# Attention and mixture-of-experts layer: a later weights load, later rounding, reads of one expert number per tile, and a one-pass combining

## The diff under test

Four things change. The second weights (w2, b2) are loaded behind batch 2's parts, no longer ahead of batch 1's. The rounding of q and k for later batches moves from slot 3 to slot 4 (ScalarE) and from slot 3 to slot 5 (VectorE). TensorE reads one expert number for each tile, two tiles ahead, where it read four for every four tiles; the first four reads move into the last batch's last slot. At the end the two results of a token lie next to each other in HBM and are combined in one VectorE pass, y0 + e^(delta) y1, with the division by the weights' sum left to the layer norm, whose eps is multiplied by the square of that sum; e^(delta) is made during the tiles, the groups are five (2, 4, 4, 4 and 2 tiles), their loads come from two queues, the root is ScalarE's, and all but the first group's final addition are VectorE's.

```diff
-    GROUP = 4
-    NG = NT // GROUP
+    GROUPS = [(0, 2), (2, 6), (6, 10), (10, 14), (14, 16)]
+    NG = len(GROUPS)
+    BY_POOL = 1
...
-            sp.dma_start(w2_sb[0:HP, :, :, :], w2.rearrange("e (c p) d -> p e c d", p=HP)).then_inc(w2_here, 16)
-            sp.dma_start(w2_sb[HP:HP + 1, :, 0, :], b2.rearrange("(a e) d -> a e d", a=1)).then_inc(w2_here, 16)
             sp.wait_ge(pads_done, 2)
             sp.dma_start(xs[DUMMY:ROWS, :], pad_rows[:, :]).then_inc(dummy_here, 16)
             for b in range(1, NB):
                 send_parts(b)
                 load_parts(b)
+                if b == 2:
+                    sp.dma_start(w2_sb[0:HP, :, :, :], w2.rearrange("e (c p) d -> p e c d", p=HP)).then_inc(w2_here, 16)
+                    sp.dma_start(w2_sb[HP:HP + 1, :, 0, :], b2.rearrange("(a e) d -> a e d", a=1)).then_inc(w2_here, 16)
...
+            for g in range(0, NG, 2):
+                lo, hi = GROUPS[g]
+                sp.dma_start(y_in[:, lo:hi, :, :], ys[256 * lo:256 * hi, :].rearrange("(t p k) d -> p t k d", p=128, k=2))\
+                    .then_inc(y_here[g], 16)
...
+            def load_expert(table, first, at):
+                _, some = nc.values_load_multi_w_load_instructions(table[0:1, 0, at:at + 1], engines=[mybir.EngineType.PE],
+                                                                   min_val=0, max_val=E - 1)
+                experts[first + at] = some[0]
...
                     if s == NB - 1:
+                        pe.wait_ge(table_a_ready, 1)
+                        for i in range(4):
+                            load_expert(table_a, 0, i)
                         pe.wait_ge(exp_done, 2 * (PAIRS * NB - 2))
...
-            load_experts(table_a, 0, 0)
             pe.wait_ge(exp_done, NU * NB)
             last_b = NB - 1
             for i in range(TILES + 2):
-                if i % 4 == 2 and i + 2 < FIRST:
-                    load_experts(table_a, 0, i + 2)
+                if 2 <= i and 4 <= i + 2 < FIRST:
+                    load_expert(table_a, 0, i + 2)
                 if i == FIRST - 2:
                     pe.wait_ge(table_b_ready, 1)
-                if i >= FIRST - 2 and (i + 2 - FIRST) % 4 == 0 and i + 2 < TILES:
-                    load_experts(table_b, FIRST, i + 2 - FIRST)
+                if FIRST <= i + 2 < TILES:
+                    load_expert(table_b, FIRST, i + 2 - FIRST)
...
-                if p == 3 and s >= 1 and s + 2 < NB:
+                if p == 4 and s >= 1 and s + 2 < NB:
                     round_qk(s + 2)
...
-                if p == 3 and s >= 1 and s + 2 < NB:
+                if p == 5 and s >= 1 and s + 2 < NB:
                     rest_of_qk(s + 2)
...
-            def weight_first(g):
-                act.wait_ge(y_here[g], 32)
...
-                for t in range(GROUP * g, GROUP * (g + 1)):
-                    last = nc.scalar.activation(y_mix[:, t, :], y_in[:, 0, t, :], ACT.Copy, scale=w_top[:, 0, t:t + 1])
...
+            def root_moe(g):
+                act.wait_ge(moe_var, g + 1)
+                at = slice(*GROUPS[g])
+                nc.scalar.activation(std[:, at], var_eps["moe"][:, at], ACT.Sqrt).then_inc(moe_std, 1)
...
+            def combine(g):
+
+                dve.wait_ge(y_here[g], 16)
+                for t in range(*GROUPS[g]):
+                    last = nc.vector.scalar_tensor_tensor(moe[:, t, :], y_in[:, t, 1, :], e_delta[:, t:t + 1],
+                                                          y_in[:, t, 0, :], ALU.mult, ALU.add)
                 last.then_inc(moe_ready, 1)
...
+            def add_moe(g):
+                dve.wait_ge(moe_n_ready, g + 1)
+                at = slice(*GROUPS[g])
+                nc.vector.tensor_tensor(out_sb[:, at, :], moe_n[:, at, :], x1_all[:, at, :], ALU.add).then_inc(out_ready[g], 1)
+
             for g in range(NG):
-                mix(g)
+                combine(g)
                 if g >= 1:
                     shifts(g - 1)
+                moe_stats(g)
+                if g - 1 >= BY_POOL:
+                    add_moe(g - 1)
             shifts(NG - 1)
+            add_moe(NG - 1)
```

More of the change, by code:

```diff
@@ L36, in sandwich_layer @@
     NOWHERE = 2 * TOK
-    FILLS = 10
+    FILLS = 11
+    E_BASE = 2.718281828459045
     KEEP = D - 1
-    GROUP = 4
-    NG = NT // GROUP
+    GROUPS = [(0, 2), (2, 6), (6, 10), (10, 14), (14, 16)]
+    NG = len(GROUPS)
+    BY_POOL = 1
     TILES = 2 * TOK // 128 + E - 1
@@ L168, in sandwich_layer @@
         den = sb("den", [128, NT])
[L169 to L172, removed]
+        e_base = sb("e_base", [128, NT])
+        eps_u = sb("eps_u", [128, NT])
+        std = sb("std", [128, NT])
+        y_in = sb("y_in", [128, NT, 2, D])
+        moe = sb("moe", [128, NT, D])
         moe_n = sb("moe_n", [128, NT, D])
@@ L286, in sandwich_layer @@
         w_step = sem("w_step")
-        w_ready = sem("w_ready")
         y_here = [sem(f"y_here{g}") for g in range(NG)]
-        mix_ready = sem("mix_ready")
         moe_ready = sem("moe_ready")
+        moe_var = sem("moe_var")
+        moe_std = sem("moe_std")
         shift_step = sem("shift_step")
@@ L293, in sandwich_layer @@
         moe_n_ready = sem("moe_n_ready")
-        out_ready = sem("out_ready")
+        out_ready = [sem(f"out_ready{g}") for g in range(NG)]
         out_sent = sem("out_sent")
@@ L384, in _ @@
                 sp.wait_ge(y_sent[n], 16 * ((TILES - n + XBUF - 1) // XBUF))
+            for g in range(0, NG, 2):
+                lo, hi = GROUPS[g]
+                sp.dma_start(y_in[:, lo:hi, :, :], ys[256 * lo:256 * hi, :].rearrange("(t p k) d -> p t k d", p=128, k=2))\
+                    .then_inc(y_here[g], 16)
             for g in range(NG):
[L386 to L393, removed]
+                sp.wait_ge(out_ready[g], 1)
+                for b in range(GROUPS[g][0] // T, GROUPS[g][1] // T):
                     sp.dma_start(out[b].rearrange("(t p) d -> p t d", p=128), out_sb[:, T * b:T * b + T, :])\
@@ L522, in second_product @@
                 last.then_inc(y_ps, 1)
+            experts = {}
+            def load_expert(table, first, at):
+                _, some = nc.values_load_multi_w_load_instructions(table[0:1, 0, at:at + 1], engines=[mybir.EngineType.PE],
+                                                                   min_val=0, max_val=E - 1)
+                experts[first + at] = some[0]
             def slot(s, p):
@@ L747, in _ @@
                     evacuate_x2T(NB - 1)
-            act.wait_ge(delta_ready, 1)
-            nc.scalar.activation(e_delta[:, :], delta[:, :], ACT.Exp).then_inc(e_delta_ready, 1)
-            def weight_first(g):
-                act.wait_ge(y_here[g], 32)
-                if g == 0:
-                    act.wait_ge(w_ready, 1)
-                for t in range(GROUP * g, GROUP * (g + 1)):
-                    last = nc.scalar.activation(y_mix[:, t, :], y_in[:, 0, t, :], ACT.Copy, scale=w_top[:, 0, t:t + 1])
-                last.then_inc(mix_ready, 1)
+            nc.scalar.preload_act_table(ACT.Sqrt)
+            for n in range(XBUF):
+                act.wait_ge(y_sent[n], 16 * ((TILES - n + XBUF - 1) // XBUF))
+            for g in range(1, NG, 2):
+                lo, hi = GROUPS[g]
+                nc.scalar.dma_start(y_in[:, lo:hi, :, :], ys[256 * lo:256 * hi, :].rearrange("(t p k) d -> p t k d", p=128, k=2))\
+                    .then_inc(y_here[g], 16)
+            def root_moe(g):
+                act.wait_ge(moe_var, g + 1)
+                at = slice(*GROUPS[g])
+                nc.scalar.activation(std[:, at], var_eps["moe"][:, at], ACT.Sqrt).then_inc(moe_std, 1)
             def scale_moe(g):
                 act.wait_ge(shift_ready, g + 1)
-                for t in range(GROUP * g, GROUP * (g + 1)):
+                for t in range(*GROUPS[g]):
                     last = nc.scalar.activation(moe_n[:, t, :], moe[:, t, :], ACT.Identity, bias=shift[:, t:t + 1],
@@ L765, in scale_moe @@
                 last.then_inc(moe_n_ready, 1)
-            weight_first(0)
-            weight_first(1)
             for g in range(NG):
-                if g + 2 < NG:
-                    weight_first(g + 2)
+                root_moe(g)
                 scale_moe(g)
@@ L1107, in _ @@
                         .then_inc(shift_step, 1)
[L1109 to L1126, removed]
+                if i == 20:
+                    dve.wait_ge(dist_ready, 1)
+                    nc.vector.tensor_tensor(delta[:, :], dist[:, :, 1], dist[:, :, 0], ALU.subtract).then_inc(delta_ready, 1)
@@ new lines, in _ @@
+                if i == 28:
+                    dve.wait_ge(e_delta_ready, 1)
+                    nc.vector.tensor_scalar(den[:, :], e_delta[:, :], 1.0, None, ALU.add).then_inc(w_step, 1)
+                if i == 29:
+                    dve.wait_ge(w_step, 1)
+                    nc.vector.scalar_tensor_tensor(eps_u[:, :], den[:, :], EPS, den[:, :], ALU.mult, ALU.mult).then_inc(w_step, 1)
+            def combine(g):
```

(35 more changed lines are left out.)

## The program it belongs to

```python
# x: (8, 256, 128), float32
x = x + _layernorm(attention(_layernorm(x)))
x = x + _layernorm(moe(_layernorm(x)))

# attention
att = jnp.einsum('blhd,bmhd->blmh', q, k) * scale
att = jax.nn.softmax(att, axis=2)
opt = jnp.einsum('blmh,blhd->blhd', att, v).reshape(b, l, d)   # v is taken at l: the weights of a row are only summed

# mixture of experts: E = 8, the 2 farthest centroids, H = 342
dist = jnp.sqrt(jnp.maximum(d2, 1e-12))
w, sel = jax.lax.top_k(dist, K)
w = jax.nn.softmax(w, axis=1)
h = silu(xs @ Wg[e] + bg[e]) * (xs @ W1[e] + b1[e])
out = out + we[:, e:e + 1] * (h @ W2[e] + b2[e])

# layer norm
(x - m) / jnp.sqrt(v + eps)                        # eps = 1e-5
```

## Where the time went without the edit

| | us |
|---|---|
| median of 3 runs (lowest, highest) | 306.58 (305.13, 306.91) |
| the profiled execution's own time | 306.9 |
| its span in the profile | 305.1 |
| busy: TensorE, VectorE, ScalarE, GpSimd | 205.4, 191.5, 183.2, 132.0 |
| first scores of batch 1 begin | 41.66 |
| first tile's gate and up products begin | 172.45 |
| the last tile's second product begins | 271.36 |
| ScalarE's first weighting of the end begins | 280.86 |
| GpSimd's last addition begins | 297.68 |

### One profiled run, no edit

The page is one execution under the profiler, slowest core; times in us unless marked ns, Lnnn a source line. Parts: engine busy times, 40 slices in busy tenths (PEclk is TensorE's granted clock), DMA queues, the critical chain, the costliest instruction groups (busy, mean ns, idle before and its releaser), DMA issues.

```text
span 305.1 us, 4911 instructions
## 1 busy us (share of the span) xinstructions
PE 205.4 (67%) x1096; PEld 151.7 (50%) x1096; DVE 191.5 (63%) x644; ACT 183.2 (60%) x709; POOL 132.0 (43%) x163
## 2 busy tenths in 40 slices
PE   1697129777776876775773599999999999970000
PEld 1464026554544654454552377766777777750000
DVE  3278148989899898988999265663433343330960
ACT  0579437998989799898987333333433333332670
POOL 3333000444346665435455506375773333351371
PEclk9997555555575555555555599999999999995555
DMA  5884444393755133242330421232222110005522
GB/s 139 234 282 128 158 124 155 111 279 105 209 186 173 35 105 122 87 138 37 3 37 1 98 44 46 71 108 73 63 59 55 52 47 26 28 12 154 123 69 69
DMA packets 37604, 30.87 MB, mean 101 GB/s; under 512 B 9341, under 2 KB 34616, under 8 KB 37576
## 3 DMA queue, kind: packets, MB, share of 16 engines
q1 hardware_dynamic: 34982, 26.29, 31.4%
q0 software_dynamic: 2272, 4.27, 4.2%
q10 hardware_dynamic: 322, 0.00, 0.1%
HBM read 20.95 MB, written 10.05 MB: 102 GB/s over the span
## 4 chain that ended last, share of the span: by engine, by line
DVE 37%; PE 36%; SPq 11%; issue 6%; DMA 6%; ACT 1%; POOL 1%; POOLq 0%
DVE neg_max L807 18%; PE psum L503 16%; PE psum L520 8%; SPq L338 5%; PE psum L511 4%; PE psum L404 2%; PE psum L445 2%; DMA qk_parts<-parts_far 2%; PE psum L496 2%; DMA parts_far<-part_lo 2%; DVE y_mix L1125 2%; SPq L302 1%; DVE x_all L846 1%; DMA y_in<-ys 1%; DVE rows L858 1%
## 5 line engine op out<-in xcount | busy, mean ns | idle before, releaser
L662 ACT ACTIVATE psum<-psum,neg_max 128x256 f32<-128x256 f32 x256 | 116.0, 479 | 12.7 <-DVE neg_max L807 12.6
L807 DVE TENSOR_REDUCE neg_max<-psum 128x2 f32<-128x512 f32 x128 | 81.2, 682 | 20.3 <-PE psum L445 20.3
L662 ACT ACTIVATION_READ_ACCUMULATOR psum<-psum,neg_max 128x1 f32 x256 | 61.4, 240 | 0.0
L503 PE MATMUL psum<-w_gu,xtT 128*128 x156 | 54.3, 471 | 6.3 <-DVE h_sb L994 3.6
L1223 POOL DMA_INDIRECT ys<-y_rows,xt x39 | 38.0, 974 | 42.1 <-ACT y_rows L689 37.3
L445 PE MATMUL psum<-qk_parts 32*128 32x256 f32 x224 | 37.6, 484 | 25.0 <-ACT psum L662 15.3
L994 DVE TENSOR_TENSOR h_sb<-psum,silu 128x342 f32<-128x342 f32 x39 | 20.1, 515 | 54.4 <-ACT silu L684 54.4
L1175 POOL DMA_INDIRECT xs<-rows,pos_u x32 | 32.0, 1000 | 33.9 <-DVE pos_u L896 26.3
L684 ACT ACTIVATE silu<-psum 128x342 f32<-128x342 f32 x39 | 17.8, 456 | 45.0 <-PE psum L503 45.0
L445 PEld LDWEIGHTS psum<-qk_parts 32*128 32x128 f32 x224 | 23.8, 300 | 39.2 <-ACT psum L662 16.9
L503 PEld LDWEIGHTS psum<-w_gu,xtT 128*128 128x128 f32 x156 | 27.5, 196 | 16.3 <-issue 9.1
(11 more groups left out here) (164 smaller groups left out, 307.7 us busy)
## 6 DMA issues: line engine op xcount, KB each, us to landing
qk_parts<-parts_far SPq DMA_DIRECT2D x28, 256.0 KB, 3.7
xt<-xs SPq DMA_DIRECT2D x39, 66.0 KB, 1.9
y_in<-ys SPq DMA_DIRECT2D x8, 256.0 KB, 4.5
parts_far<-part_hi SPq DMA_DIRECT2D x7, 256.0 KB, 2.1
parts_far<-part_lo SPq DMA_DIRECT2D x7, 256.0 KB, 2.1
w_gu<-in_wg SPq DMA_DIRECT2D x1, 1368.0 KB, 8.4
w_gu<-in_w SPq DMA_DIRECT2D x1, 1368.0 KB, 11.8
w_sb<-in_w SPq DMA_DIRECT2D x1, 1368.0 KB
```

The source lines that it names most:

```text
L503: last = nc.tensor.matmul(bank_gu(i, m), xtT[:, i % 3, :], w_gu[:, m, bass.ds(e, 1), :], start=True, stop=True)
L662: last = nc.scalar.activation(scores, scores, ACT.Exp, bias=neg_max[:, s % 2, 2 * p + i, half:half + 1], accum_out=row_sum[:, s % 2, at:at ...
L807: nc.vector.tensor_reduce(neg_max[:, s % 2, 2 * p + i, :], pair_banks(n)[:, i, :].rearrange("p (h m) -> p h m", h=2), AX.X, ALU.max, negat ...
```

## A guess before measuring

TensorE was taken as the limit in the expert tiles, at 2.26 us a tile, and as waiting at the start; 306.6 - 9.5 - 6 - 1.3 - 1 = 288.8 us, predicted as 289 us, range 284.5 to 294.5 us.

## On the chip

| | before | after |
|---|---|---|
| median of four runs, us (lowest, highest) | 306.55 (305.13, 306.91) | 284.62 (284.38, 285.47) |
| span of the profiled execution, us | 305.1 | 282.9 |
| busy: TensorE, VectorE, ScalarE, GpSimd, us | 205.4, 191.5, 183.2, 132.0 | 206.2, 193.5, 179.7, 126.9 |

The account below looks back on a forecast made before the run.

Parts of the forecast that it names:

- The send of batch 1's parts: Start, sync queue: with the second weights load behind batch 2's parts, the send leaves near 22.6 us; 9.5 us off.
- The moved load costs nothing later: Sync queue from about 40 us: held 8 to 18 us, batch 3's parts wanted at about 67 us, so no cost.
- Single reads of expert numbers hide behind the second product: Expert tiles, TensorE: about eight bubbles of 0.8 us go, as one read is shorter than the second product; 6 us off.
- The rival, that one read stalls TensorE as long as four: Expert tiles: all 39 tiles pay 0.8 us, 25 us more, kernel about 320 us; slower by over 1% given 0.04.
- The first reads, moved into the last batch, save 1.3 us: Before the first tile: the first read, which leaves 1.40 us, now sits inside the last batch; 1.3 us off.
- The rounding a slot later changes at most 0.5 us: Attention batches: the slot by which the rounding moves changes little, within 0.5 us.
- The end gains 1 us net: End: ScalarE's 1.28 us of weighting go, smaller first transfers bring perhaps 0.7, VectorE's extra work costs 1 back; net 1 us.

## Looking back

### Why the prediction was right, and which steps missed

The kernel got faster, from 306.55 to 284.62 us, by taking away waits. The largest one, and the main cause, is the second weights load at the start: in front of batch 1's parts it held the sync queue for 15.8 us, and the parts, ready at 22.55 us, were not sent until 29.8 us. With that load alone put back in front the kernel took 294.43 us, 9.8 us more.

**The send of batch 1's parts: right.** The forecast was 9.5 us; the first scores came 9.60 us earlier. In the kernel before, the send was issued right behind the 15.81 us of the load, in the order of the sync queue's program. Those 15.81 us are the record of the biases b2, a small transfer right behind the weights w2; the two were moved together, and no run shows which of them holds the queue. The Trainium skill, "DMA: Bandwidth & Descriptors", section "Queues, rings and completion order", says that the descriptors of one ring are consumed in ring order on each DMA engine. The trace shows the same order where transfers are issued; no run here shows it inside the rings.

**The moved load costs nothing later: right.** An estimate gave 8 to 18 us of held queue; it was 11.63 us, from 40.09 us, and the parts of batch 3, sent at 51.77 us, were there in time. From batch 1's scores to the first tile the changed kernel took 127.99 us, and 128.03 us with the load alone put back in front.

**Single reads of expert numbers hide behind the second product: right.** Six us were forecast; the tiles shortened by 5.18 us, and with reads of four put back alone they took 99.82 instead of 94.43 us and the kernel 5.6 us more. A read of four leaves 0.54 to 0.80 us of issue at seven of eight places (0.17 to 0.18 us at the first) and makes the next products 0.26 us longer; a single one leaves none but at one tile (0.17 us). One new wait works against the gain: at that tile TensorE stands 1.12 us for VectorE, which has been working out the second table of tiles; no run takes that wait away. The rival, that one read stalls TensorE as long as four, would have shown a gap at each of the 39 tiles. The Trainium skill, "TensorE: Matmul & The Clock Gate", section "Architectural detail: the array is 16× 32×32, not 1× 128×128", puts TensorE's queue at 64 deep. That fits a read that passes while 0.67 us of second product is still to run; no run here shows the depth.

**The first reads, moved into the last batch, save 1.3 us: wrong.** They saved nothing. The forecast took them to be hidden there, but they stayed on the path: TensorE stood 2.65 us ahead of the first transposes, of which only 0.67 us fell into the wait for the first tile's rows and 1.98 us came behind it, where one read of four behind the transposes had cost 1.40 us. The first product began at 160.05 us, against 160.04 us with the read of four left behind the transposes. Whether the earlier place alone would have helped, with one read of four, no run shows.

**The rounding a slot later changes at most 0.5 us: wrong in size.** Put back alone, it costs 2.15 us. VectorE makes 0.66 us of low parts per batch; in the old place they delayed the normed rows, for which a transpose and dot products wait, and VectorE then stood up to 0.51 us until those were there. In the new place the low parts fall into that wait. The five batches that round gained; the one that does not was as long as before (16.53 and 16.63 us). A higher clock is not behind it: eight products of a batch's scores took 0.51 us at the higher level and 0.81 us at the lower, and in the changed kernel they took 0.81 us in every batch. Of the 2.80 us that the attention gained, 0.60 us are not explained by any run.

**The end gains 1 us net: right up to the last addition, wrong behind it.** From the last second product to the last addition 0.76 us went. The forecast took the end of the last addition for the end of the kernel. It put at nothing, without a reason, what comes behind it. GpSimd's closing drain, a record at the end of its program, goes on for some 6 us after its last work. Before, that work was the last addition; the drain ended at 304.8 us, 3.3 us after the sync queue had seen the last store land, and the span ended right behind it, at 305.1 us. Those 3.3 us are most of the 3.86 us gained behind the last addition. The change gave the last additions to VectorE, and the drain was over 9 us before the end. With the last addition alone put back on GpSimd the kernel took 288.78 us, 4.2 us more, though the addition itself was only 0.30 us longer.

So the sum of 17.8 us had 1.3 us too much for the first reads, 0.8 us for the reads among the tiles and 0.2 us for the end up to its last addition, and lacked 0.1 us at the send, 2.8 us in the attention and 3.9 us behind the last addition: that makes the 22.2 us between the spans (the terms are rounded), 21.9 us between the medians. That the time still fell inside the range, by 0.1 us, is luck: the terms claimed too high, 2.3 us together, offset a third of those left out.

### What to carry to other kernels

Look at which transfers stand in a queue ahead of the one that the next stage waits for: a load that is wanted 100 us later can hold the issuing queue for 10 us and more. Read registers one at a time where the engine has queued work to run meanwhile; without such work four single reads left 1.98 us on the path here, where one read of four left 1.40 us. Read the closing records of every engine: the one that works last should not be the one that needs longest to close, here GpSimd with about 6 us. And on an engine that sets the pace, look for a wait that work from ahead of it can fill.

### What the runs showed that was not expected

GpSimd's closing drain took 6.7 to 7.2 us with the last addition in it; the other engines' took under 1 us, apart from ScalarE's 2.0 us before, which covers its last work.

The page's mean granted clock rose from 0.71 to 0.96, and this explains nothing. The trace's clock records begin at 23.2 us in the kernel before and at 164.3 us, within the tiles, in the changed one; ahead of the first record the page counts 1.00. Four executions of the changed kernel showed means of 0.96, 0.76, 0.81 and 0.74 and took 284.4 to 285.5 us. The products of the first scores, from the timelines; before, at a recorded clock of 1.00 (2.4 GHz) from 23.2 to about 26.6 us and of 0.50 (1.2 GHz) behind it:

```profile
23.64 1.13 PE L445 MATMUL psum<-k_first,q_first 32*128 32x256 f32 x8 [0.30 <-ACT psum L662]
...
27.91 2.08 PE L445 MATMUL psum<-k_first,q_first 32*128 32x256 f32 x8 [0.75 <-ACT psum L662]
```

And after, where the page shows 1.00 without a record:

```profile
23.71 2.08 PE L447 MATMUL psum<-k_first,q_first 32*128 32x256 f32 x8 [0.30 <-ACT psum L664]
```

Eight products took 1.13 us at one level and 2.08 us at the other, and 2.08 us in the changed kernel: it was at the lower level there. A clock row is worth checking against the length of a matmul that occurs in both kernels.
